# A vision transformer block on eight cores: the load of the small vectors moved to ScalarE's queue, and VectorE's passes on them moved ahead of the second embedding weights

## What was changed

The load of the vectors is issued by ScalarE as its first instruction and no longer by GpSimd. On VectorE `vector_parts()` now stands between the first and the second piece of the embedding weights; before, it stood between the second and the third.

```diff
@@ gpsimd
-            pool.dma_start(vec[:], vectors).then_inc(ld_vec, 16)
             const(pool.memset(eps[:], EPS))
             const(pool.memset(ones[:], 1.0))
@@ scalar
         def _(act):
 
+            act.dma_start(vec[:], vectors).then_inc(ld_vec, 16)
             act.preload_act_table_set("natural_log_exp_and_others")
@@ vector
             centred(0)
+            vector_parts()
             centred(1)
-            vector_parts()
             centred(2)
```

## What the kernel has to compute

```python
def reference(x, cls_tok, tok_W, tok_b, Wq, bq, Wk, bk, Wv, bv, Wp, bp, gate, up, down, shared_up, shared_down):
    h = patches(x) @ tok_W + tok_b                 # 32 images, 36 patches of 768 numbers, D = 256
    h = concatenate([cls_tok, h], axis=1)          # 37 tokens for each image
    h = h + attention(layernorm(h))                # 16 heads; weights binarised: mean|W| * sign(W), + bias
    h = h + experts(layernorm(h))                  # 16 experts of 128, 4 taken per token; shared part of 512
    return h
```

## The kernel as it stood

| what | us |
|---|---|
| time, median of 3 runs | 53.42 (52.78 to 53.54) |
| time of the profiled execution | 53.24 |
| its span on the slowest core (core 6) | 51.5 |
| spans of all cores | 50.3 to 51.5 |
| busy in the span: TensorE, VectorE, ScalarE, GpSimd | 45.5, 29.8, 21.2, 23.8 |
| granted TensorE clock, all cores | 1.000 |
| the vectors' load, issue to landing (the issue starts at 1.33) | 3.9 |
| table load of ScalarE | from 0.81, 1.28 long |
| first embedding weights taken up | 3.81 |

### Its profile

The page is one execution under the profiler, slowest core; times in us unless marked ns, Lnnn a source line. Parts: engine busy times, 40 slices in busy tenths (PEclk is TensorE's granted clock), DMA queues, the critical chain, the costliest instruction groups (busy, mean ns, idle before and its releaser), DMA issues.

```text
span 51.5 us, 1243 instructions; the slowest of 8 cores (50.3 to 51.5 us)
## 1 busy us (share of the span) xinstructions
PE 45.5 (88%) x429; PEld 38.4 (74%) x429; DVE 29.8 (58%) x106; ACT 21.2 (41%) x54; POOL 23.8 (46%) x69
## 2 busy tenths in 40 slices
PE   3999998919959999999799999999999999999800
PEld 1333938719946678897599999999898979999600
DVE  0875078013899979997404689999905929300310
ACT  3607077097198896574234499333303300000000
POOL 1867719200199999498775558987000000000000
PEclk9999999999999999999999999999999999999999
DMA  0489799989930183799999999999310000000030
GB/s 0 95 267 119 262 281 159 179 226 310 373 126 0 35 273 124 175 289 289 277 264 324 283 312 315 337 289 366 143 32 0 0 0 0 0 0 0 0 97 21
DMA packets 4038, 8.56 MB, mean 166 GB/s; under 512 B 576, under 2 KB 1728, under 8 KB 4032
## 3 DMA queue, kind: packets, MB, share of 16 engines
q1 hardware_dynamic: 4000, 8.48, 56.4%
q0 software_dynamic: 32, 0.01, 0.3%
HBM read 8.33 MB, written 0.15 MB: 165 GB/s over the span
## 4 chain that ended last, share of the span: by engine, by line
PE 68%; DMA 13%; SPq 5%; issue 3%; DVE 3%; ACT 1%; DVEq 0%; ACTq 0%
PE ps L987 21%; PE ps L1039 20%; DMA wT<-in_attn_wT 13%; PE ps L921 5%; PE ps L881 4%; PE ps L895 3%; PE ps L910 3%; SPq L236 3%; PE ps L858 2%; SPq L232 2%; PE ps L942 2%; PE ps L875 2%; PE ps L930 2%; PE ps L1006 1%; PE ps L1029 1%
## 5 line engine op out<-in xcount | busy, mean ns | idle before, releaser
L1039 PE MATMUL ps<-g,down 128*128 128x148 f32 x80 | 10.9, 292 | 0.0
L1039 PEld LDWEIGHTS ps<-g,down 128*128 128x128 f32 x80 | 10.3, 190 | 0.2
L987 PE MATMUL ps<-xn,up 128*128 128x148 f32 x64 | 9.1, 292 | 0.0
L987 PEld LDWEIGHTS ps<-xn,up 128*128 128x128 f32 x64 | 8.3, 190 | 0.1
L821 PE MATMUL ps<-const-float32-0.0 128*128 128x512 bf16 x16 | 5.6, 518 | 0.9 <-PEq L1110 0.9
L545 ACT ACTIVATE th<-ps 128x296 f32<-128x296 f32 x8 | 3.2, 413 | 6.2 <-PE ps L987 4.2
L712 DVE TENSOR_TENSOR g<-g,ps 128x296 f32<-128x296 f32 x8 | 3.2, 458 | 2.8 <-PE ps L1029 2.8
L821 PEld LDWEIGHTS ps<-const-float32-0.0 128*128 128x128 bf16 x16 | 1.9, 131 | 3.7 <-issue 3.3
L846 PEld LDWEIGHTS ps<-xT,tokw_c 128*128 128x128 f32 x24 | 3.2, 189 | 0.9 <-DMA xT<-in_patches 0.7
L846 PE MATMUL ps<-xT,tokw_c 128*128 128x144 f32 x24 | 3.4, 293 | 0.2 <-DMA xT<-in_patches 0.2
L706 DVE SCALAR_TENSOR_TENSOR g<-th,ps 128x296 f32<-128x296 f32 x8 | 3.6, 452 | 0.0
(11 more groups left out here) (141 smaller groups left out, 86.1 us busy)
## 6 DMA issues: line engine op xcount, KB each, us to landing
up<-in_up_w SPq DMA_DIRECT2D x5, 512.0 KB, 9.8
down<-in_down_w SPq DMA_DIRECT2D x5, 512.0 KB, 13.5
wT<-in_attn_wT SPq DMA_DIRECT2D x4, 256.0 KB, 8.0
tokw<-in_tok_w SPq DMA_DIRECT2D x3, 256.0 KB, 5.0
wn<-in_attn_w SPq DMA_DIRECT2D x3, 256.0 KB, 8.5
xT<-in_patches SPq DMA_DIRECT2D x3, 144.0 KB, 5.2
out_hT<-res SPq DMA_DIRECT2D x2, 74.0 KB, 1.8
vec<-in_vectors POOLq DMA_DIRECT2D x1, 6.0 KB, 3.9
```

Source lines behind the costliest of these rows:

```text
L987: mm = pe.matmul(ps[:, U_RING[j % 4], i * N:(i + 1) * N], up[:, PAIR * j + i, kt], tokens[:, kt], start=(kt == 0), stop=(kt == DT - 1))
L1039: mm = pe.matmul(ps[:, ACC[dt], 0:N], down[:, PAIR * j + i, dt * 128:(dt + 1) * 128], g[:, j, i], start=(j == 0 and i == 0), stop=(j == NP ...
```

## On the chip

New time over old: 1.0063, so slower.

| | before | after |
|---|---|---|
| time, median of 20 runs each (us) | 53.38 | 53.58 |
| range (us) | 52.73 to 54.06 | 53.16 to 54.64 |
| ratio, 95% interval | | 1.0063 (1.0032 to 1.0093) |
| time of the profiled execution (us) | 53.24 | 53.27 |
| its slowest core and span (us) | core 6, 51.5 | core 7, 51.6 |

By the ratio the kernel became 0.6% slower, about 0.3 us. On another chip the same comparison, 12 runs of it, gave 1.0049 (1.0001 to 1.0097).

A forecast was written before the change was run, and what follows sets the result against it. The first transposed attention weights' transfer, to 10.39 us, was taken to bound the start, with the squares at 10.95. The earlier load brought nothing and slack hid the 0.4 us slip: sum 0.0, forecast 53.3 us, between 52.7 and 53.9.

The forecast's parts named there:

- The vectors' load: Kernel start: issued by ScalarE, it lands before 5.2 us, but TensorE takes the vectors only at 6.28, so it brings nothing.
- the prediction's strongest way to slower: Kernel start: vectors' small packets delay all later transfers; with 0.7 us delay, 54.5 us; slower by over 2%: chance 0.08.
- The gain of 0.4 us: Attention weights' load: a shorter transfer without the software queue would give some 0.4 us; faster by over 2%: chance 0.08.
- VectorE's small passes on the vectors: VectorE, before the second centring: about 0.60 us from about 6.85, after TensorE's mean is ready at 6.78.
- The slip of TensorE's second embedding block: TensorE's second block, started at 7.91 before, slips about 0.4 us; its matmuls end at 10.6 instead of 10.2.
- The 0.9 us: Before the first square at 10.95: its half of the embedding is ready about 10.05, leaving 0.9 us slack; path change 0.0.
- All that follows hangs on those squares one for one: After ScalarE's squares for the first variance at 10.95 us: everything later was said to shift by the same amount.

## Review

### Why the prediction of no change was wrong

What happened: VectorE's new order made TensorE's second embedding block wait. With the order changed alone, the mean span of all cores (from a core's first to its last instruction) rose by 0.20 us (0.05 to 0.36) on one chip and 0.26 us (0.14 to 0.39) on another; with the load moved alone it stayed (0.03 and -0.02 us). That order is the main cause that the runs support; it covers about half of the 0.49 us (0.35 to 0.63) that the whole change added to the mean span on a third chip. The time of the slowest core rose 0.6% (1.0032 to 1.0093) with the whole change; the order alone gave 1.0020 and 1.0015 there, with intervals that hold 1.

The prediction took the change to be free: it let the second block slip by 0.4 us behind the small passes, and held that ScalarE's squares of the embedding, which the first normalisation needs, would still wait for the attention weights. Its steps in turn:

- **The vectors' load was said to bring nothing where it lands earlier, and cost nothing on ScalarE: about right.** It landed in 3.0 to 3.7 us instead of 3.4 to 6.3. That TensorE takes the vectors only after its first block did not hold on two cores of before, where the mean waited 0.76 and 0.75 us for them; but there the second patches landed later still. The start of ScalarE's table load went from 0.81 to 1.23 us, long before the first embedding weights. Moved alone, the load changed the mean span by 0.03 and -0.02 us. Three copies of it cost 0.17 us, so the prediction's strongest way to slower, small packets among the first weights, seems to exist and is small for one load; no run shows the 0.7 us of delay in the transfers that it was priced at. The gain of 0.4 us that a move off GpSimd's queue might have brought did not show either.
- **VectorE's small passes on the vectors were said to take 0.60 us from the end of TensorE's mean: right.** On core 7 after the change they ran from 7.71 to 8.32, where the mean ended at 7.60. Such a pass takes 0.15 to 0.17 us for 2 to 8 numbers on each partition. The Trainium skill (VectorE: DVE Perf Modes, section on the TRN2 errata) has for a vector operation that reads PSUM about 120 cycles beside the elements, by estimate 0.13 us at its 0.96 GHz; the trace agrees roughly, with 0.15 and 0.16 for the two that read PSUM. The three that read SBUF alone took 0.15 to 0.17 us as well, so the trace does not show that PSUM sets this time.
- **The slip of TensorE's second embedding block was said to be 0.4 us: the term was mis-sized.** It was taken from one core, on which the second patches landed late. What the order fixes is a distance. With the new order no second block started less than 2.17 us after the mean's matmuls; before, 1.23 us were enough on some cores, the time of the mean and the filler matmuls. On core 1 it is 2.23 against 1.23 us, a slip of 1.0 us; on a core whose second patches land late it is nothing (core 5: 2.49 us before already).
- **The embedding was said to be ready 0.9 us before the squares could start, since they stand behind the attention weights, and so the path to gain 0.0 us: this step failed.** The 0.9 us were read on core 6, the slowest of the profiled execution, and taken to hold for the kernel. The chains of the other cores, in the same trace of before, say otherwise. Core 0:

```profile
2.65 5.98 DMA xT<-in_patches
...
8.68 1.25 PE ps L846 x8
...
9.99 0.74 PE ps L846 x4
...
10.83 0.39 ACT square L446
```

On cores 0, 2 and 4 the embedding itself, and not the attention weights, ended last before the squares. There is no slack there. Worked out core by core from that trace, with 2.23 us from the mean to the second block, the first normalisation comes 0.32, 0, 0.37, 0.5, 0.06, 0, 0 and 0.24 us later on cores 0 to 7: 0.19 us in the mean, and some 0.15 us on the slowest. The order alone measured 0.20 and 0.26 us in the mean.

- **"All that follows hangs on those squares one for one" was too strong.** Two more passes ahead of the centring of the second weights moved the second block by 0.46 us on every core, and the mean span only by 0.10 us (-0.06 to 0.25) and the time by nothing. Part of a delay can be hidden where another load would have been waited for anyway, such as the transposed key weights. In the trace of before the chain of core 1 has:

```profile
4.07 8.48 DMA wT<-in_attn_wT
12.55 0.02 issue
12.57 0.64 ACT sign L433
```


Why a small thing is hard to see here: the time is the largest of eight spans, and each span has several ends that compete. On two of the three slowest cores of before (1 and 5) the transposed key weights landed at 12.6 us and decided, and a slip of the embedding is free there up to that point. Beside that, the wait for the completion of the last store took 1.3 us on most cores and up to 2.5 us on others, up to 2.3 under the kernel before too. It is part of every span and differs from one execution to the next.

Still open: the whole change cost 0.49 us (0.35 to 0.63) in the mean span, about 0.2 more than the order and the load moved alone add up to; these were measured on two other chips and never beside it. Nothing in the traces of their first 15 us accounts for this. Nor do their ends: the last addition began at 48.32 and 48.40 us in the mean of the cores in the two traces of the changed kernel, at 48.54 and 48.30 in the two of before, and at 48.62 in both with the order alone. The wait for the last store was 1.69 us in the mean in the changed kernel's trace on the third chip, against 1.36 and 1.45 in the two of before; whether the missing part lies in that wait is not shown. And that the slowest core's 0.3 us are the order's is inferred from the mean span and the chains; by the time alone neither half could be told from no change, since the kernel before against itself also came out at 1.0037.

### What to carry to other kernels

Work on an in-order engine that needs another engine's result is not cheap because it is short: put ahead of work that needs only a load, it ties that work to the other engine. Here TensorE's second block came 2.2 us after its mean of the vectors at the earliest, instead of 1.2. Read the slack on every core, not only on the slowest of one execution, since the slowest core changes from run to run; where the metric is the slowest of eight, the mean of all spans shows an effect of 0.2 us that the time hides. The Trainium skill says of VectorE that its queue is one in-order queue (DVE: scalar operands, raw-bit mode, write accounting and state across instructions, section Flops that outlive an instruction); on core 7 after the change VectorE stood idle for another 1.05 us with its next weights landed, and then did its 0.61 us of small passes first.

### What the runs showed of the hardware that was not expected

- In the traces of before, of the change and of either half of it, the 12 warm-up matmuls of 512 columns ended anywhere from 4.98 to 6.13 us, with the granted clock recorded as 1.00 in both cases. Where they ended at 6.13 they had run in steps of 0.43 us to the end (core 1 after the change: 5.28 us for 12), and the mean started at 6.9 to 7.4 us. In the kernel before, the second block stood 1.23 to 1.70 us behind the mean on these cores, so the new order moves it most there; the chain of core 1 after the change begins with these matmuls. The Trainium skill (TensorE: Matmul & The Clock Gate, Part 1) gives 426.7 ns from start to start for 512 columns at 1.2 GHz and 215.7 at 2.4; the trace's 0.43 us is the lower level.
- With TensorE's four small matmuls for the mean of the vectors moved ahead of the eight of its first embedding block, TensorE stood still for 1.2 to 2.9 us some 15 to 17 us later, on seven of eight cores, and six of them then showed a granted clock of 0.50 for 3 to over 6 us: 59.34 us against 53.96. The cause was not tested.
- The same 6 KB load took 3.4 to 6.3 us from GpSimd's issue to landing over all traces, and 2.9 to 4.2 us from ScalarE's.
